# Soft mixture-of-experts dispatch: units run on across the four expert groups

**Profile.** One profiled execution on the slowest core, in us unless ns is written; L12 is line 12 of the kernel. 1 busy time (PEld: TensorE's weight loads), 2 busy tenths in 40 slices (PEclk: granted clock), 3 DMA queues, 4 the chain that ended last, 5 costly groups with the idle time before them and its releaser, 6 DMA issues. The chain is left out here.

```text
span 3296.5 us, 50055 instructions
## 1 busy us (share of the span) xinstructions
PE 2782.7 (84%) x16112; PEld 2206.1 (67%) x16112; DVE 2200.8 (67%) x3777; ACT 1649.5 (50%) x3284; POOL 1356.7 (41%) x1263
## 2 busy tenths in 40 slices
PE   6988998999889719991479999999999972888898
PEld 5666766666667519991358888888888851555598
DVE  5666556566665327664579999999999968333354
ACT  4434444344343204440357877777777741334443
POOL 3545556556464230003126666666666642000100
PEclk9999999999999859995689999999999985999899
DMA  4000000000000132322322333333333221222222
GB/s 145 1 7 6 17 8 1 22 7 1 13 1 1 50 127 97 113 69 62 98 72 98 122 113 107 117 116 104 120 110 110 94 87 38 64 65 71 82 102 90
DMA packets 168553, 224.63 MB, mean 68 GB/s; under 512 B 12384, under 2 KB 137312, under 8 KB 163424
## 3 DMA queue, kind: packets, MB, share of 16 engines
q1 hardware_dynamic: 165216, 213.02, 19.5%
q0 software_dynamic: 3072, 8.39, 0.8%
HBM read 178.38 MB, written 42.99 MB: 67 GB/s over the span
## 5 line engine op out<-in xcount | busy, mean ns | idle before, releaser
L759 POOL TENSOR_TENSOR attn_probs<-attn_probs,attn_rinv 128x1024 f32<-128x1024 f32 (+6 forms) x256 | 355.7, 1396 | 312.7 <-DVE attn_rinv L609 303.5
L687 ACT ACTIVATE attn_probs<-attn_score,attn_nmax 128x1024 f32<-128x1024 f32 (+6 forms) x256 | 213.7, 835 | 242.0 <-DVE attn_nmax L604 235.6
L502 PE MATMUL attn_score<-attn_kT,attn_qT 128*128 128x512 f32 (+3 forms) x1248 | 309.7, 377 | 15.8 <-ACT attn_probs L687 15.4
L483 PE MATMUL attn_bank<-attn_pT,attn_V 128*128 128x512 f32 (+3 forms) x832 | 318.2, 534 | 0.9 <-ACT attn_pT L564 0.9
L751 POOL TENSOR_TENSOR attn_rs<-attn_raw,attn_in_rope 64x512 f32<-64x512 f32 x160 | 238.9, 1493 | 191.2 <-ACT attn_raw L664 184.9
L1826 ACT ACTIVATE ssm_decay<-ssm_decay,ssm_tab 128x128 f32<-128x128 f32 x1024 | 312.2, 392 | 0.0
L512 PE MATMUL attn_tbank<-main_ident,attn_probs 128*128 128x128 f32 x1376 | 206.5, 284 | 85.1 <-DVE attn_pT L562 67.7
L483 PEld LDWEIGHTS attn_bank<-attn_pT,attn_V 128*128 128x128 f32 x832 | 159.8, 196 | 151.8 <-issue 131.2
L502 PEld LDWEIGHTS attn_score<-attn_kT,attn_qT 128*128 128x128 f32 x1248 | 217.9, 191 | 54.2 <-issue 10.5
L1743 PE MATMUL ssm_ybank<-ssm_wout,ssm_yg 128*128 128x256 f32 x1024 | 245.5, 383 | 2.5 <-issue 2.5
L512 PEld LDWEIGHTS attn_tbank<-main_ident,attn_probs 128*128 128x128 f32 x1376 | 161.5, 145 | 124.0 <-issue 52.7
(11 more groups left out here) (283 smaller groups left out, 6214.1 us busy)
## 6 DMA issues: line engine op xcount, KB each, us to landing
ssm_decay<-sums_rows SPq DMA_DIRECT2D x128, 512.0 KB, 3.7
ssm_eacb<-decay_rows SPq DMA_DIRECT2D x224, 128.0 KB, 3.1
ffn_w_in<-moe_w_dram SPq DMA_DIRECT2D x16, 1024.0 KB, 6.1
logit_rows<-soft_logits SPq DMA_DIRECT2D x32, 512.0 KB, 3.2
comb_logits<-logit_rows SPq DMA_DIRECT2D x16, 1024.0 KB, 4.8
moe_in<-disp_zeros SPq DMA_DIRECT2D x4, 1280.0 KB, 8.5
ffn_rows<-moe_in SPq DMA_DIRECT2D x8, 640.0 KB, 7.1
moe_out<-ffn_result SPq DMA_DIRECT2D x8, 640.0 KB, 6.4
```

Of the source, the lines that this page charges most:

```text
L483: last = nc.tensor.matmul(out[:, q0:], V[b][:, j, :], pT[c][:, j, q0:], start=(j == 0), stop=(j == nb - 1))
L502: last = nc.tensor.matmul(score[u % 2][:, c0:c1], qp[:, i * P:(i + 1) * P], kp[:, c0:c1], start=(n == 0), stop=(n == 2))
L687: nc.scalar.activation(probs[u % NP][:, 0:keys_of(i)], score[u % 2][:, 0:keys_of(i)], ACT.Exp, bias=nmax[:, u % NP:u % NP + 1], scale=1.0, ...
L759: nc.gpsimd.tensor_tensor(row, row, rinv[:, u % NP:u % NP + 1].broadcast_to([P, keys_of(i)]), ALU.mult)\
```

**Starting point.**

| what | value |
|---|---|
| time, median of 3 runs | 3288.65 us (3286.99 to 3299.08) |
| profiled execution: its own time | 3298.29 us |
| profiled execution: its span | 3296.5 us |
| TensorE (PE) busy over the span | 2782.7 us (84%) |
| VectorE (DVE) busy | 2200.8 us (67%) |
| ScalarE (ACT) busy | 1649.5 us (50%) |
| dispatch stage's scores, first and last start | 2795.7 and 3084.2 us |
| mean granted clock of TensorE | 0.925 |

**Reference program.**

```python
x_n = _l2norm(x_ln, -1) * scale
mu_n = _l2norm(mu, 0)
logits = jnp.einsum('bnd,des->bnes', x_n, mu_n)
dispatch = jax.nn.softmax(logits, axis=1)            # over the 1024 rows
combine = jax.nn.softmax(logits.reshape(B, N, E * S), axis=-1)
slot_in = jnp.einsum('bnd,bnes->besd', x_ln, dispatch)
h = jax.nn.gelu(jnp.einsum('besd,edh->besh', slot_in, W1) + b1[None, :, None, :], approximate=False)
slot_out = jnp.einsum('besh,ehd->besd', h, W2) + b2[None, :, None, :]
out = jnp.einsum('bsd,bns->bnd', slot_out.reshape(B, E * S, D), combine)
```

**Change tried.** The scores, the row maxima, the exps and the logits copies of unit 0 of the next group move from the head of that group into the last step of this one. `copy_mu` of the next group stands in VectorE's step 6, right after the row maximum of unit 7, which waits for the last scores that read the old columns. TensorE's wait for mu's columns moves into `scores`, for unit 0. The last group is written out beside the first, so the loop has two groups. SyncE's program stays: it loads a group's expert weights once the group before is finished, then stores the logits.

```diff
         def run(eng, group):
             group(0)
-            with eng.Fori(1, NEG) as g:
+            with eng.Fori(1, NEG - 1) as g:
                 group(g)
+            group(NEG - 1)
+
+        def unit_after(it, u):
+            if u + 1 < NU:
+                return it, u + 1
+            return None if isinstance(it, int) and it + 1 == NEG else (it + 1, 0)
...
# TensorE
-                        wait(pe, logits_copied, it * NU + max(u - 1, 0))
+                        if u == 0:
+                            pe.wait_ge(mu_ready, it * 2 + 2)
+                        wait(pe, logits_copied, it * NU + u - 1)
...
-                    pe.wait_ge(mu_ready, it * 2 + 2)
-                    scores(0)
                     for u in range(NU):
-                        if u + 1 < NU:
-                            scores(u + 1)
+                        after = unit_after(it, u)
+                        if after:
+                            scores(*after)
                         transposes(u)
                         for x in items_of_step(u):
                             item(x)
                     for x in last_items:
                         item(x)
 
+                scores(0, 0)
                 run(pe, group)
...
# VectorE
-                    wait(dve, score_done, it * NU)
-                    copy_mu(it)
-                    row_max(0)
                     for u in range(NU):
+                        after = unit_after(it, u)
                         invert(u)
-                        if u + 1 < NU:
-                            row_max(u + 1)
+                        if after:
+                            row_max(*after)
+                            if after[1] == NU - 1 and unit_after(*after):
+                                copy_mu(it + 1)
                         copy_half(dve, it, u, 0)
...
+                copy_mu(0)
+                row_max(0, 0)
                 run(dve, group)
...
# ScalarE
-                        wait(act, half_done, (it * NU + max(u - 1, 0)) * HT)
-                        wait(act, rinv_done, it * NU + max(u - 3, 0))
+                        wait(act, half_done, (it * NU + u - 1) * HT)
+                        wait(act, rinv_done, it * NU + u - 3)
...
-                    exps(0)
-                    copy_logits(0)
                     for u in range(NU):
-                        if u + 1 < NU:
-                            exps(u + 1)
-                            copy_logits(u + 1)
+                        after = unit_after(it, u)
+                        if after:
+                            exps(*after)
+                            copy_logits(*after)
                         copy_half(act, it, u, 1)
...
+                exps(0, 0)
+                copy_logits(0, 0)
                 run(act, group)
```

More of the change, by code:

```diff
@@ L2333, in _, with scores @@
             def _(pe):
-                def group(it):
-                    def scores(u):
+                def scores(it, u):
                         b, e = divmod(u, EG)
-                        wait(pe, logits_copied, it * NU + max(u - 1, 0))
+                        if u == 0:
+                            pe.wait_ge(mu_ready, it * 2 + 2)
+                        wait(pe, logits_copied, it * NU + u - 1)
                         for c in range(S // BANK):
@@ L2344, in scores, with group @@
                         last.then_inc(score_done, 1)
+                def group(it):
                     def transposes(u):
@@ L2422, in copy_mu, with row_max @@
                             .then_inc(mu_ready, 1)
+                def row_max(it, u):
+                    dve.wait_ge(score_done, it * NU + u + 1)
+                    v.tensor_reduce(nmax[:, u % 4:u % 4 + 1], score[u % 2][:, :], AX.X, ALU.max, negate=True).then_inc(max_done, 1)
                 def group(it):
-                    def row_max(u):
-                        dve.wait_ge(score_done, it * NU + u + 1)
-                        v.tensor_reduce(nmax[:, u % 4:u % 4 + 1], score[u % 2][:, :], AX.X, ALU.max, negate=True).then_inc(max_done, 1)
                     def invert(u):
@@ L2461, in _, with exps, copy_logits, group @@
             def _(act):
-                def group(it):
-                    def exps(u):
+                def exps(it, u):
                         act.wait_ge(max_done, it * NU + u + 1)
-                        wait(act, half_done, (it * NU + max(u - 1, 0)) * HT)
-                        wait(act, rinv_done, it * NU + max(u - 3, 0))
+                        wait(act, half_done, (it * NU + u - 1) * HT)
+                        wait(act, rinv_done, it * NU + u - 3)
                         nc.scalar.activation(probs[u % 2][:, :], score[u % 2][:, :], ACT.Exp, bias=nmax[:, u % 4:u % 4 + 1],
                                              scale=1.0, accum_out=rsum[:, u % 4:u % 4 + 1]).then_inc(exp_done, 1)
-                    def copy_logits(u):
+                def copy_logits(it, u):
                         wait(act, logits_out[u % 2], 16 * (it * (NU // 2) + u // 2))
                         nc.scalar.activation(logits[u % 2][:, :], score[u % 2][:, :], ACT.Copy).then_inc(logits_copied, 1)
+                def group(it):
                     def finish(x):
```

**Outcome.** Faster: a run takes 0.51% less time than it did.

The changed kernel took 3273.14 us (median of 10 runs, 3266.08 to 3280.81) against 3288.73 us before (10 runs, 3283.43 to 3299.08). The medians differ by 15.6 us, half a per cent; the ratio is 0.9949 with a 95% interval of 0.9934 to 0.9964.

The account below looks back on a forecast made before the run. TensorE was taken to set the stage's pace. Per boundary, 8.1 us gained less 2.4, 0.5 and 0.5 lost gave net 4.7, at three boundaries 14 us, so 3274 us, range 3266 to 3282.

Parts of the forecast that it names:

- the two classes: Whole kernel's time: faster by over 0.5% (chance 0.40) and within 0.5% (chance 0.57); slower had 0.03.
- The last products start 2.4 us later: Group boundary, before the last products: ScalarE's half copy queues behind the new unit's softmax work, start near 2935.0, 2.4 us lost.
- From the end of the products to the new group's first transposes: Group boundary, after the last products: only unit 1's scores lie between, 3.7 us instead of 11.8, 8.1 us gained.
- Unit 1's softmax brings a new wait of 0.5 us: New group's start: softmax needs 4.9 us against 1.1 + 3.4 us of TensorE's other work, about 0.5 us lost.
- The slower rate after the longer pause before the products: Group boundary, last products: TensorE may run slower after the longer pause, another 0.5 us lost.
- The forecast's way to a slower time: Last products all at 1.2 GHz: 15.89 us becoming up to 31.8, 10.7 us lost per boundary, 3321 us; slower had chance 0.03.

**Why the prediction was right, and which term was mis-sized.**

The forecast was 3274 us within 3266 to 3282, and 0.57 for a change within half a per cent. Measured were 3273.14 us and 15.6 us less than before, at the edge between the two classes.

**The main cause.** At the group boundaries TensorE had three pauses of 1.6 to 2.2 us on its path, for mu's columns and for two softmax results, and behind them many of its matmuls ran at 1.2 GHz and not at 2.4 (the granted clock was 0.50 in the last transposes and 0.56 in the first 4.4 us of the products behind them at the second boundary). The change fills or removes these three, at the price of a longer pause before the last products (0.78 us became 3.2 to 3.3) and, at two of three boundaries, a new one of 1.3 us. So the dispatch stage, which is the whole of what was changed, lost 17.0 us: 7.5 us of TensorE's idle time and 9.5 us of its busy time, for the same matmuls (idle 38.2 to 30.7 us, busy 285.7 to 276.2, mean granted clock 0.91 to 0.94). That the pauses cost through the clock was shown by the kernel before with its order kept and useless matmuls put into the same three waits: the stage fell by 16.2 us (323.95 to 307.72) at a granted clock of 0.97. The useless matmuls took 20.0 us and TensorE's idle time fell by 17.4 (38.2 to 20.8), so the waits as a whole were no shorter; the kernel's own matmuls took 266.8 us where they had taken 285.7. The Trainium skill, "TensorE: Matmul & The Clock Gate", Part 1 on the HAM clock gate, says that the throttled state is the default and activity releases it. The traces agree: matmuls that compute nothing of use, put ahead of the last transposes, turned 15.89 us of products into 13.97.

**Step by step, at the second boundary.**

- *The last products start 2.4 us later, since ScalarE's copy stands behind the next unit's exp and logits copy.* Right: from the transposes of unit 6 to the products passed 10.16 us (2918.93 to 2929.09) against 7.87 before (2924.72 of the trace before to 2932.59), 2.3 us more. With both engines' copies of the group's last transposes put ahead of the next unit's work the wait fell from 3.33 to 0.78 us, and the stage by 13.0 us more, to 293.98 us; that kernel took 3260.1 us, 0.9885 of the kernel before.
- *From the end of the products to the new group's first transposes, 3.7 us instead of 11.8: 8.1 gained.* It took 2.8 us (2948.46 to 2951.30), 8.9 gained. The scores ran at the full clock, 3.06 us and not 3.7. At the first boundary they took 5.49 us at a granted clock of 0.50, more than the 3.7 that the forecast had as the most.
- *Unit 1's softmax brings a new wait of 0.5 us.* It was 1.31 us. The 4.9 us of softmax were right (2951.50 to 2956.44), but TensorE's work beside it was taken as 1.1 + 3.4 us and took 3.7: blocks of transposes and of scores overlap at their ends, so the sum of their lengths is more than their time. At the third boundary, into the written-out last group, there was no such wait.
- *The slower rate after the longer pause before the products may take 0.5 us.* This is the step that was wrong, in sign and size. The products took 13.97 us and not 15.89, 1.9 us gained, although the pause ahead of them was 3.33 us and not 0.78. The rows suggest that the last pause doesn't decide alone: before, a pause of 2.16 us and only eight transposes stood ahead of the 0.78 us one; after, scores and transposes without a pause. But with that same order after the change the products took 16.82 us at the first boundary and 15.67 at the third, so how this goes is not shown.

At this boundary that makes -2.3 + 8.9 - 1.3 + 1.9 = 7.2 us; between the transposes of unit 6 and of the next group's unit 2 the traces have 48.54 us before and 41.25 after, 7.3. Forecast were 4.7. The first boundary gained 3.1 us, since its products stayed slow (16.82 us), the third 8.2, and the last group gave 1.7 back. Their sum is 16.9, where 14 was forecast. That the total came out so near is in part luck: the first boundary and the last group gave less than forecast, the other two boundaries more, mostly by the faster clock that the forecast had not counted.

**What is not the cause.** The last group written out took the stage from 324.0 to 322.1 us when it was the only edit, with a ratio of 0.9989 (0.9979 to 0.9999): at most a small part. How the parts of the change share the gain is less sharp. Mu's columns early and the group written out, with unit 0 left at the head, gave 11.0 of the 17 us and the scores made ahead the other 6, in single traces, between which the last group, with the same code in both, differed by 2.5 us. The block of useless matmuls in the changed kernel's 3.33 us wait brought the products to 13.97 us at all three boundaries (16.82, 13.97 and 15.67 with the change), but only 2.7 us for the stage.

**The forecast's way to a slower time**, products at 1.2 GHz all through, was not seen: the slowest such block in the changed kernel took 16.82 us, against 16.71 at the same boundary before. Its price was also too high: it doubled 15.89 us, of which a part was slow already. A block at 1.00 takes 13.97 us, so all of it at 1.2 GHz would be about 28 us, an estimate by doubling, and not 31.8.

**Left open.** Why the products behind nearly the same wait (3.17, 3.33 and 3.33 us) took 16.82, 13.97 and 15.67 us at the three boundaries, with the same order of work ahead of them. The Trainium skill says, in the same part of "TensorE: Matmul & The Clock Gate", that how many matmuls run slow varies with when the work falls; no run here separates that from something else.

**What to carry to other kernels.**

Price a TensorE pause by two terms, its length and the slow matmuls behind it, and read both from the rows: compare a block behind a pause (15.89 us, 7.40, 1.97) with the same block elsewhere (13.97, 5.86, 1.09). A cheap test of the second term is useless matmuls into a bank that is overwritten anyway; if the time falls, moving real work there is worth trying. And when work is moved ahead of a boundary, look at what it passes in the queues of the other engines: the one copy that the last products need belongs ahead of the next unit's exp, which, with VectorE's copy put first as well, was worth another 13 us of the stage.

**What the runs showed of the hardware.**

- No pause of TensorE at the boundaries of the kernel before was longer than 2.3 us, outside the end of the last group (5.91 us), and yet filling three pauses at each boundary with useless matmuls took 16 us off a stage of 324, in which TensorE was idle for 38.
- The place of ScalarE's table load differs between a loop and written-out code. At the third boundary before, in the loop, the load starts only when the row maximum is there, and the exp follows it:

```profile
3041.03 1.28 ACT L2467 ACT_TABLE_LOAD   x1 [9.83 <-DVE soft_nmax L2427]
3042.32 1.11 ACT L2467 ACTIVATE soft_probs<-soft_score,soft_nmax 128x1024 f32<-128x1024 f32 x1
```

  After, in the written-out group, it lies in idle time, and unit 1's transposes did not wait there:

```profile
3020.56 1.28 ACT L2476 ACT_TABLE_LOAD   x1
3026.43 1.12 ACT L2476 ACTIVATE soft_probs<-soft_score,soft_nmax 128x1024 f32<-128x1024 f32 x1 [4.59 <-DVE soft_nmax L2434]
```

  For the gelu it is the other way round: TensorE waits 0.80 us for it in the loop and 2.13 or 2.14 in the written-out groups, where the load starts only when the product is there. The Trainium skill, "ScalarE: Activation LUTs", What ACT_TABLE_LOAD costs, has about 1283 ns for the load; the trace agrees with 1.28 us.
- A logits copy at the third boundary of the changed kernel waited 0.63 us for the store of earlier logits, which SyncE issues behind the next weights' loads; TensorE then waited 0.49 us for ScalarE's half copy, and 1.44 us in the kernel with the two copies put ahead of the next unit's work.
